# Macaron block on one core: the stage lists of all five queues in another order

## The edit

Only the table `STAGES` changes. Each of the five lists holds the same stages as before, in another order; the code of each stage and everything else is the same. The lists are long; below is the core of the diff.

- sync: x 1, x 2, x 3 are issued ahead of every weight; wv moves from the 2nd to the 9th load, wg and w3 ahead of it; the small loads go behind wq.
- gpsimd: `x2b 0` and `x2b 1`, which stood together in the middle of unit 5's multiplies, move to unit 3's and to the place behind `kv 5 9`; `mrs 3` and `skip 3` move from behind `kv 5 10` to behind `kv 5 9` (three multiplies later); `xs 2 0` moves ahead of unit 5, `xs 2 1` to the end.
- vector: `amax 1 0` stands before `stats 1 1`; `vsum` behind `moments 0`; `res 3` moves from among unit 5's scans to among unit 4's; `stats 2 2` and `amax 2 1` move back behind unit 5's last product.
- tensor: the weight preparation (`wquant`) comes first; many first-norm, sum, up and down stages trade places with neighbours.
- scalar: orders follow those of tensor and vector; the number of table loads is the same.

```diff
--- before.py
+++ after.py
@@ -92,8 +92,8 @@
 
 STAGES = {
     "sync": stages(
-        "x 0, wload wv, x 1, x 2, x 3, x 4, x 5, small, wload wk, wload wq, wload w2, wload w3, wload wg, wload "
-        "wo, wload w1, wload wl, load 0 0, load 0 2, load 0 4, load 0 6, load 0 1, load 0 3, load 0 5, load 0 7, "
+        "x 0, x 1, x 2, x 3, wload wg, x 4, wload w3, wload wk, wload wv, wload wq, small, wload wo, x 5, wload "
+        "w2, wload wl, wload w1, load 0 0, load 0 2, load 0 4, load 0 6, load 0 1, load 0 3, load 0 5, load 0 7, "
         "load 0 8, load 0 10, load 0 12, load 0 14, load 0 9, load 0 11, load 0 13, load 0 15, load 1 0, load 1 "
         "2, load 1 4, load 1 6, load 1 1, load 1 3, load 1 5, load 1 7, load 1 8, load 1 10, load 1 12, load 1 "
         "14, load 1 9, load 1 11, load 1 13, load 1 15, load 2 0, load 2 2, load 2 4, load 2 6, load 2 1, load 2 "
@@ -102,67 +102,67 @@
...
-        "load 5 8, load 5 10, load 5 12, load 5 14, load 5 9, store 0, load 5 11, load 5 13, load 5 15, store 1, "
+        "load 5 8, load 5 10, load 5 12, load 5 14, load 5 9, load 5 11, load 5 13, load 5 15, store 0, store 1, "
...
     "gpsimd": stages(
-        "bias, xb 0, xs 1 0, xs 1 1, xs 1 2, xb 1, nbz, xb 2, xb 3, wvc, xs 1 3, xs 1 4, xb 4, xb 5, nm 0, nm 1, "
...
-        "11, kv 4 13, kv 4 15, skip 1, kv 5 0, kv 5 2, kv 5 4, kv 5 6, xs 2 0, kv 5 1, kv 5 3, kv 5 5, x2b 0, x2b "
-        "1, kv 5 7, kv 5 8, kv 5 10, mrs 3, skip 2, skip 3, kv 5 12, kv 5 14, kv 5 9, kv 5 11, kv 5 13, xs 2 1, "
-        "kv 5 15, mrs 4, mrs 5, x2b 2, skip 4, x2b 3, skip 5, xs 2 2, xs 2 3, x2b 4, xs 2 4, xs 2 5, x2b 5"),
+        "bias, xs 1 0, xs 1 1, xs 1 2, xb 0, xb 1, xs 1 3, xb 2, wvc, nm 0, xb 3, nm 1, xb 4, nbz, kv 0 0, kv 0 "
...
+        "kv 3 3, x2b 0, kv 3 5, kv 3 7, kv 3 8, kv 3 10, kv 3 12, mrs 2, kv 3 14, skip 1, kv 3 9, kv 3 11, kv 3 "
...
+        "4 12, kv 4 14, kv 4 9, xs 2 0, kv 4 11, kv 4 13, kv 4 15, kv 5 0, kv 5 2, kv 5 4, kv 5 6, kv 5 1, kv 5 "
+        "3, kv 5 5, kv 5 7, kv 5 8, kv 5 10, kv 5 12, kv 5 14, kv 5 9, mrs 3, skip 3, kv 5 11, x2b 1, kv 5 13, kv "
+        "5 15, mrs 4, x2b 2, x2b 3, mrs 5, skip 4, x2b 4, skip 5, xs 2 1, xs 2 2, xs 2 3, xs 2 4, xs 2 5, x2b 5"),
     "scalar": stages(
-        "cen 1 0, wround, round 1 0, cen 1 1, cen 1 2, xqT 1 0, wqT, cen 1 3, cen 1 4, round 1 1, kg1T, round 1 "
-        "2, nrs 0, xqT 1 1, xqT 1 2, gw, xnT 1 0, round 1 3, round 1 4, v 0, cen 1 5, z 0, k 0, nrs 1, xqT 1 3, "
...
-        "a 4, k 5, xnT 2 2, v 5, table silu, silu 2 0, table exp, z 5, osq 3, table silu, silu 2 1, round 2 0, "
-        "silu 2 2, table exp, rstd 3, a 5, sq 3, norm2 3, xqT 2 0, osq 4, xin 5, xnT 2 3, cen 2 1, rstd 4, table "
-        "silu, g 5, cen 2 2, silu 3 0, silu 3 1, sq 4, osq 5, norm2 4, silu 3 2, table exp, rstd 5, round 2 1, "
...
+        "cen 1 0, wround, cen 1 1, wqT, cen 1 2, round 1 0, cen 1 3, xqT 1 0, round 1 1, round 1 2, xqT 1 1, "
+        "round 1 3, xqT 1 2, xqT 1 3, nrs 0, kg1T, cen 1 4, xnT 1 0, nrs 1, gw, v 0, perm, xnT 1 1, cen 1 5, k 0, "
...
+        "silu 2 0, table exp, a 4, cen 2 0, z 5, table silu, osq 3, silu 2 1, table exp, k 5, rstd 3, round 2 0, "
+        "a 5, table silu, silu 2 2, xqT 2 0, sq 3, norm2 3, table exp, cen 2 1, osq 4, xnT 2 3, rstd 4, table "
+        "silu, g 5, silu 3 0, sq 4, osq 5, norm2 4, xin 5, silu 3 1, table exp, rstd 5, table silu, silu 3 2, xnT "
...
     "tensor": stages(
-        "xqT 1 0, wquant, ffn 1 0, gate1T, warm 5, xqT 1 1, gatew, xqT 1 2, xnT 1 0, ffn 1 1, ffn 1 2, v 0, kz 0, "
-        "xqT 1 3, q 0, xqT 1 4, warm 5, ffn 1 3, warm 8, xnT 1 1, xqT 1 5, v 1, ffn 1 4, g 0, q 1, xnT 1 2, kz 1, "
...
-        "2 0, sum 3 2, sum 3 3, q 5, up 2 1, up 2 2, var 3, sum 4 0, sum 4 1, down 2 0, wo 3, down 2 1, xqT 2 0, "
-        "down 2 2, sum 4 2, sum 4 3, ffn 2 0, xnT 2 3, g 5, var 4, up 3 0, sum 5 0, sum 5 1, up 3 1, wo 4, sum 5 "
...
+        "wquant, warm 5, xqT 1 0, ffn 1 0, xqT 1 1, warm 5, xqT 1 2, xqT 1 3, ffn 1 1, gate1T, ffn 1 2, gatew, "
+        "xnT 1 0, v 0, q 0, xnT 1 1, ffn 1 3, kz 0, v 1, xqT 1 4, warm 8, g 0, kz 1, xqT 1 5, ffn 1 4, xnT 1 2, q "
...
+        "0, kz 5, q 5, sum 3 2, sum 3 3, up 2 1, var 3, up 2 2, wo 3, xqT 2 0, sum 4 0, sum 4 1, down 2 0, down 2 "
+        "1, down 2 2, sum 4 2, sum 4 3, xnT 2 3, ffn 2 0, var 4, g 5, up 3 0, wo 4, sum 5 0, sum 5 1, up 3 1, sum "
...
     "vector": stages(
-        "consts, stats 1 0, wmax, stats 1 1, amax 1 0, stats 1 2, stats 1 3, amax 1 1, amax 1 2, stats 1 4, ffn 1 "
-        "0, vsum, moments 0, amax 1 3, norm1 0, stats 1 5, amax 1 4, ffn 1 1, ffn 1 2, moments 1, moments 2, "
-        "norm1 1, decay 0, amax 1 5, norm1 2, ffn 1 3, scan 0 0, scan 0 2, scan 0 4, moments 3, scan 0 6, scan 0 "
...
-        "scan 4 9, scan 4 11, hid 2 2, on 3, scan 4 13, scan 4 15, scan 5 0, scan 5 2, scan 5 4, scan 5 6, scan 5 "
-        "1, stats 2 1, res 3, scan 5 3, scan 5 5, scan 5 7, scan 5 8, qs 4 2, qs 4 3, x2 2, qs 5 0, ffn 2 0, qs 5 "
-        "1, og 4, scan 5 10, stats 2 2, scan 5 12, scan 5 14, scan 5 9, scan 5 11, on 4, amax 2 1, scan 5 13, "
...
+        "consts, stats 1 0, wmax, amax 1 0, stats 1 1, stats 1 2, stats 1 3, amax 1 1, amax 1 2, amax 1 3, ffn 1 "
+        "0, stats 1 4, moments 0, vsum, ffn 1 1, norm1 0, moments 1, ffn 1 2, stats 1 5, norm1 1, moments 2, amax "
+        "1 4, ffn 1 3, amax 1 5, decay 0, moments 3, scan 0 0, scan 0 2, scan 0 4, norm1 2, scan 0 6, scan 0 1, "
...
+        "3, stats 2 0, hid 2 0, scan 4 0, scan 4 2, scan 4 4, scan 4 6, scan 4 1, scan 4 3, qs 4 0, og 3, scan 4 "
+        "5, hid 2 1, amax 2 0, decay 5, scan 4 7, on 3, scan 4 8, scan 4 10, scan 4 12, qs 4 1, scan 4 14, res 3, "
+        "qs 4 2, scan 4 9, scan 4 11, scan 4 13, hid 2 2, scan 4 15, scan 5 0, scan 5 2, qs 4 3, stats 2 1, scan "
+        "5 4, scan 5 6, scan 5 1, scan 5 3, scan 5 5, scan 5 7, qs 5 0, qs 5 1, og 4, scan 5 8, scan 5 10, on 4, "
...
```

## What the kernel has to compute

```python
x = x + 0.5 * ffn(layernorm(x), weight, bias)      # int8-rounded x and weight, 256 -> 256
x = x + attn(layernorm(x), ...)
x = x + 0.5 * ffn(layernorm(x), weight, bias)

def attn(x, ...):                                  # 16 heads, key width 8, value width 16
    xn = rmsnorm(x, ln1_w)
    q, k, v = xn @ Wq, xn @ Wk * scaling, xn @ Wv
    gk = log_sigmoid(xn @ Wkg1 @ Wkg2 + bkg2) / 16
    g = xn @ Wg + bg
    S = S * exp(gk)[..., None] + k[..., None] * v[..., None, :]   # scan over 512 tokens
    o = einsum('bhk,bhkd->bhd', q, S)
    o = silu(g) * (o - mean(o)) * rsqrt(var(o) + 1e-5)
    x = x + o @ Wo
    xn2 = rmsnorm(x, ln2_w)
    return x + silu(xn2 @ W1) * (xn2 @ W3) @ W2    # hidden width 704
```

## Baseline

| what | value |
|---|---|
| time, median of 3 runs (lowest to highest) | 155.09 us (154.88 to 155.46) |
| span of the profiled execution | 152.4 us |
| TensorE matmuls busy | 132.1 us (87%) |
| VectorE busy | 124.1 us (81%) |
| ScalarE busy | 99.0 us (65%), 19.2 us of it 15 table loads |
| GpSimd busy | 93.3 us (61%) |
| chain that ended last, by engine | PE 35%, ACT 8%, issue 7%, DVE 7%, POOL 7%, DMA 6%, SPq 5% |

### One profiled run, no edit

One profiled execution on the slowest core, in us unless ns is written; L12 is line 12 of the kernel. 1 busy time (PEld: TensorE's weight loads), 2 busy tenths in 40 slices (PEclk: granted clock), 3 DMA queues, 4 the chain that ended last, 5 costly groups with the idle time before them and its releaser, 6 DMA issues.

```text
span 152.4 us, 3278 instructions
## 1 busy us (share of the span) xinstructions
PE 132.1 (87%) x908; PEld 104.3 (68%) x908; DVE 124.1 (81%) x312; ACT 99.0 (65%) x232; POOL 93.3 (61%) x212
## 2 busy tenths in 40 slices
PE   0049498989897999999999999999999999999941
PEld 0044384968674898859896687887787969879710
DVE  3399999999999999989999999998983342516983
ACT  3569699697799974699188785239813557544360
POOL 3179987599878998997679881339231016814140
PEclk9999999999999999999999999999999999999996
DMA  4958946656678878877756662000400000000124
GB/s 135 272 123 299 299 123 100 102 87 102 101 101 160 152 142 146 142 143 143 116 92 100 103 102 33 0 0 0 86 0 4 0 2 0 4 0 2 34 69 140
DMA packets 20946, 14.33 MB, mean 94 GB/s; under 512 B 3696, under 2 KB 20416, under 8 KB 20928
## 3 DMA queue, kind: packets, MB, share of 16 engines
q1 hardware_dynamic: 20512, 13.73, 45.4%
q10 hardware_dynamic: 416, 0.39, 1.3%
HBM read 4.68 MB, written 1.05 MB: 38 GB/s over the span
## 4 chain that ended last, share of the span: by engine, by line
PE 35%; ACT 8%; issue 7%; DVE 7%; POOL 7%; DMA 6%; SPq 5%; POOLq 1%; DVEq 0%; ACTq 0%
PE bank L779 20%; PE bank L945 7%; DMA kv<-v_sb 6%; SPq L464 4%; POOL kv L552 3%; DVE kv L1112 2%; PE bank L908 2%; PE bank L825 2%; PE bank L887 2%; ACT L597 2%; ACT xT L668 1%; ACT squares L745 1%; POOL mrs L560 1%; ACT cen L758 1%; DVE bank L1064 1%
## 5 line engine op out<-in xcount | busy, mean ns | idle before, releaser
L552 POOL TENSOR_TENSOR kv<-kv,k_sb 128x128 f32<-128x128 f32 (+1 forms) x96 | 50.3, 548 | 7.6 <-DMA kv<-v_sb 6.8
L1112 DVE TENSOR_TENSOR_SCAN kv<-bank,kv 128x128 f32<-128x128 f32 (+1 forms) x96 | 46.7, 536 | 1.7 <-POOL kv L552 1.2
L779 PE MATMUL bank<-xT,w 128*128 128x128 f32 (+1 forms) x240 | 38.8, 312 | 0.1
L779 PEld LDWEIGHTS bank<-xT,w 128*128 128x128 f32 x240 | 34.0, 191 | 3.6 <-issue 1.6
L945 PE MATMUL bank<-w,hid 128*128 128x256 f32 (+1 forms) x96 | 24.6, 392 | 0.0
L825 PE MATMUL bank<-ident,cen 128*128 128x128 f32 x64 | 10.9, 284 | 12.4 <-ACT cen L639 10.3
L945 PEld LDWEIGHTS bank<-w,hid 128*128 128x128 f32 (+1 forms) x96 | 16.8, 189 | 5.0 <-issue 3.4
L1125 DVE TENSOR_TENSOR qs<-kv,bank 128x512 f32<-128x512 f32 (+1 forms) x24 | 19.8, 851 | 0.0
L597 ACT ACT_TABLE_LOAD x15 | 19.2, 1283 | 0.3
L825 PEld LDWEIGHTS bank<-ident,cen 128*128 128x128 f32 x64 | 7.4, 143 | 14.9 <-issue 10.5
L557 POOL TENSOR_SCALAR mrs<-ssum 128x1 f32<-128x1 f32 (+1 forms) x6 | 1.1, 191 | 19.2 <-ACT squares L745 19.2
(11 more groups left out here) (111 smaller groups left out, 248.3 us busy)
## 6 DMA issues: line engine op xcount, KB each, us to landing
kv<-v_sb SPq DMA_DIRECT2D x64, 64.0 KB, 2.4
kv<-v_sb SPq DMA_DIRECT2D x32, 128.0 KB, 3.7
w<-L_attn_W SPq DMA_DIRECT2D x3, 640.0 KB, 5.5
x_in<-L_attn_x SPq DMA_DIRECT2D x4, 128.0 KB, 5.9
x_in<-L_attn_x SPq DMA_DIRECT2D x2, 256.0 KB, 6.1
out<-x_in SPq DMA_DIRECT2D x4, 128.0 KB, 1.8
out<-x_in SPq DMA_DIRECT2D x2, 256.0 KB, 2.3
w_in<-L_ffn_weight ACTq DMA_DIRECT2D x1, 256.0 KB, 3.4
```

Source lines behind the costliest of these rows:

```text
L552: pool.tensor_tensor(slot, slot, k_sb[:, tokens(u)], ALU.mult).then_inc(kv_ready, 1)
L779: mm = pe.matmul(dst, weights[k], xT[:, k, tokens(u)], start=(k == 0), stop=(k == KC - 1))
L1112: dve.tensor_tensor_scan(slot, bank[u % 2][:, 0:T], slot, first, ALU.mult, ALU.add).then_inc(scanned, 1)
```

## A guess before measuring

It took the chain through unit 3's recurrence and second norm (80 to 104 us), then a full TensorE, to set the end. Sum: 155.1 - 1.5 (middle) - 0.5 (start), tail 0 = 153.1 us, range 150.0 to 156.6.

## Timing with the edit

The kernel now needs 0.59% more time.

| | before | after |
|---|---|---|
| median of 12 runs each, alternating | 154.81 us | 154.99 us |
| lowest to highest | 153.39 to 155.53 us | 154.04 to 155.58 us |
| ratio, 95% interval | | 1.0059 [1.0032, 1.0085] |
| span of the profiled execution | 152.4 us | 153.5 us (its time 155.31 us) |

The kernel got 0.6% slower by the ratio; 153.1 us had been forecast. The ratio compares fast runs alone, so it is not the quotient of the two medians, which differ by 0.1% only.

The account below looks back on a forecast made before the run.

Parts of the forecast that it names:

- the wait of 3.50 us on GpSimd as a gain of 1.5 us: GpSimd before x2b 1, 80 to 104 us: moving x2b 1 behind mrs 3 gains about 1.5 of 3.50 us net.
- whatever brings the up projection of unit 3 forward moves the end: TensorE behind 106.20 us: it is simply full there (10.00 of 10.00 us, 110 to 120), so an earlier projection pays.
- The start, counted as 0.5 us gained: Start: x 1 issued ahead ends VectorE's 2.21 us idle; 0.5 us counted after vsum and ffn 1 1 eat some.
- the 1 us that the tile might come earlier: TensorE's first normalised tile, at 17.92 us after 1.95 us idle, can come perhaps 1 us earlier.
- The tail, counted as 0: After the last down projection: the same sequence as before, 0 us.
- The risk that was named: wv and the small loads too late: Start: tensors land 2 to 3 us late, VectorE never recovers; 155.1 - 1.5 + 3.0, about 156.7 us.
- The measured side, slower: Whole kernel: the outcome of a slower kernel, given a chance of 0.23.

Follow-up runs that it names:

- The mixes with cuts at 52 and 68 us: New order in each compute queue up to 52 or 68 us, with its whole transfer list, old order after; 156.55 us and 155.48 us.

## Looking back

### Why the prediction was wrong

**The outcome.** The new order is 0.6% slower by the ratio (1.0059, 1.0032 to 1.0085). The main cause is two stages placed too late, for which TensorE, the engine that sets the end, waits. The first is VectorE's `ffn 2 0`, which empties the PSUM bank that the up projection of unit 3 fills. It ended at 108.98 us while TensorE stood idle inside that projection; from its first matmul to the next stage it is 4.10 us, and 3.45 without the wait. The second is the last `silu` and `hid` of unit 5, which went behind the rounding and maxima of other units and opened a gap in the last down projection (3.43 us where 3.05 suffice). With both put back the kernel took 153.91 us, 0.7% less than the kernel before by the ratio; in the runs without a dip of the clock it took 153.53 us, against 154.69 for the changed kernel and 153.84 for the old one. In the traces TensorE takes 43.01 us from that up projection to its last stage in the changed kernel, 42.40 in the old one and 41.98 with both put back. Those two placements are shown to be the loss.

**The step that failed: the wait of 3.50 us on GpSimd as a gain of 1.5 us.** The prediction took a piece of the chain of waits for something that can be shortened, and held that whatever brings the up projection of unit 3 forward moves the end. The wait was worth nothing: the old kernel with `x2b 1` alone moved behind `mrs 3` measured 0.9993 [0.9964, 1.0021], no change. GpSimd's idle time before `mrs 3`, 4.98 us already, grew to 8.70 us, since `mrs 3` waits for the squares of ScalarE, these for `res 3`, and VectorE reached `res 3` 5.74 us behind unit 1's x2 where it had taken 5.75 us. The rest of the new order, which has `res 3` ahead of most of unit 4's late scans, did bring the second norm of unit 3 forward, by up to 1.74 us (99.82 against 101.56 us in the changed kernel with only the tail put back, whose order is the same up to there). The up projection began 0.38 us earlier in that trace, 0.06 us later in the one with both stages put back, and 0.55 us later in the changed kernel's own, where the clock rose late. The reason is that TensorE's list ahead of it holds the same work in both orders and TensorE was already busy 29.80 of the 30.00 us from 80 to 110 us; an earlier input has no idle time to give back there. What could move the end was less work or fewer idle stretches on TensorE, and the new order put two idle stretches behind that point.

**The start, counted as 0.5 us gained.** VectorE did wait less for x (1.14 us for x 2 instead of 2.21 for x 1), and no gain at the end came of it. In the three traces with the new start whose clock rose between 11.28 and 11.58 us the first normalised tile came at 17.62 to 17.87 us, against 17.92 in the old kernel, and TensorE idled 0.19 to 0.69 us for VectorE's `norm1 0` before it. Of the 1 us that the tile might come earlier 0.05 to 0.30 us was left; the prediction had VectorE's `vsum` and `ffn 1 1` ahead of `norm1 0` eat half of it, and VectorE's list ahead of `norm1 0` ate nearly all. The share of each stage was not measured. In the changed kernel's own trace the tile came at 18.48 us; there the clock rose at 16.05 us only. The new start with the old rest took 155.27 us, ratio 1.0013 [0.9976, 1.005], and without a dip 154.47 us, 0.6 us more than the old kernel. The start is no gain; whether it is a small loss, and why, was not tested apart.

**The tail, counted as 0.** The prediction called the sequence after the last down projection unchanged, and it is. But the waits ahead of the last of its matmuls are not: the order of `silu 5 2`, `hid 5 2` against `round 2 3`, `round 2 4`, `amax 2 4` stands in the diff and was not weighed. The gap is 0.38 us; with the tail put back alone the kernel took 154.16 us without a dip, 0.5 us less. The wait inside the up projection, 0.65 us, had no term in the sum either.

**The risk that was named: wv and the small loads too late.** It did not come true. `vsum` followed the instruction ahead of it without a wait, at 14.73 us, and the first 10 us moved 232 GB/s where the prediction had reckoned with the old kernel's 174. (Its sum for this case gives 156.6 us, not 156.7.) The measured side, slower, had been given a chance of 0.23, and it came about for another reason. The range of 150.0 to 156.6 us held the time by its width and by no term of the sum; the middle was 1.9 us off.

**What hid part of the loss.** The medians of all runs differ by 0.1% only. The old kernel more often has runs with a low mean clock, 54 of 99 under 0.984 against 3 of 12 for the changed one, and such runs take about 1.3 us longer (155.18 against 153.84 us). For the old order of the start the link with idle stretches is shown from one side: six unread matmuls in a 1.95 us idle stretch of TensorE at 16 us removed the dips (0 of 12 runs) and took 1.0 us off the median. With eight fewer at 24 us 11 of 12 runs were low, but in the trace the dip lies ahead of the place, so that the removal caused it is not shown. For the new start no such link is shown: over the seven kernels that have it 36 of 84 runs were low, not clearly fewer than 54 of 99, and unread matmuls added in three places of it left 4 of 12. The Trainium skill, "TensorE: Matmul & The Clock Gate", section "Part 1: The HAM clock gate", says that "the default state is throttled, and activity releases the throttle". The traces agree in part: behind windows in which TensorE was busy 1.75 to 2.52 of 4.00 us the clock fell to a mean of 0.57 to 0.70 over the next four, and behind one with 3.23 it stayed at 1.00; but in the trace of the kernel before it stayed at 1.00 behind 1.92. By the section "Terms" of the same page of the Trainium skill the penalty is the throttled time times the share of the clock that is lost, which makes half of the dip, an estimate of 1.7 us for 3.41 us; the medians of the runs show 1.3 us.

**Still open.** Between 52 and 68 us the new order loses ground on TensorE: at `q 4`, ahead of which both lists hold the same stages, the changed kernel is at 68.12 us and the old one at 67.43. Much of that is the late clock of this trace; with the tail put back alone, in the same order, `q 4` starts at 67.18 us. The mixes with cuts at 52 and 68 us made waits of their own and could not pin down a cause. The one idle stretch of TensorE that the changed kernel's trace lists there is 0.19 us. Open too is why single runs at the full clock spread by 1 to 2 us, and why the two stages put back one by one gained more in the runs (0.5 and 1.2 us) than in the traces (0.38 and 0.65 us).

### What to carry to other kernels

Before a wait on the chain is counted as a gain, look in the windows at the engine that sets the end: if it is busy throughout that stretch, nothing upstream of it can pay, and only its idle stretches are for sale. When queues are reordered, check for each fill of a PSUM bank which instruction empties it and where that now stands in its own queue, and check the last inputs of the last long stage. Before believing half a per cent, sort the runs by their mean granted clock, and look in the two traces when the clock first rises: here that alone moved everything behind it by 0.9 us. Where two traces differ in that, compare the time between two points that both lists reach with the same work behind them.

### What the runs showed of the hardware

- The same program shows two kinds of runs on one core. For the kernel before they were 155.11 us (68 runs with a mean granted clock under 0.987) and 153.84 us (31 runs). Eight of the twelve traces of its variants have a stretch of 3.41 us (once 6.83) at a granted clock of 0.50, the others none.
- Unread matmuls in an idle stretch of 1.95 us at 16 us made the kernel faster at the median, 153.77 against 154.79 us, with 0 of 12 runs under 0.984 instead of 16 of 29. With another order of the start, three fills left 4 of 12.
- The dip is not tied to the start: a mix of the two orders that left TensorE busy 1.77 of 4.00 us at 54 us had a clock of 0.59 in the four us behind it.
- With the same order of the start, the clock was recorded as 1.00 from 11.41 us on in one run and from 16.05 us in another; the same five matmuls of 512 columns took 1.24 us in the first and 2.34 us in the second, and the up projection at 106 us began 0.93 us apart.
- Every trace ends at a granted clock of 0.50, from shortly before or after the last matmuls on (149.18 us in the kernel after, whose last stage on TensorE begins at 149.76; 150.03 in the kernel before, with 148.60). It lowers the mean clock of a run without a dip to 0.986.
